# Attention contexts computed feature-major: values stationary, divided probabilities moved, head transposes dropped

### Which function is being tuned?

```python
q = split_heads(x @ wq + bq)
k = split_heads(x @ wk + bk)
v = split_heads(x @ wv + bv)
scores = jnp.einsum('bhqd,bhkd->bhqk', q, k) * scaling
scores = scores + attn_bias[:, None, :, :]
attn = jax.nn.softmax(scores, axis=-1)
ctx = jnp.einsum('bhij,bhjd->bhid', attn, v)
ctx = ctx.transpose(0, 2, 1, 3).reshape(b, n, d)
attn_out = ctx @ wo + bo
x = _rmsnorm(x + attn_out, alpha1, gamma1)
ff = jax.nn.silu(x @ w1 + b1) @ w2 + b2
x = _rmsnorm(x + ff, alpha2, gamma2)
```

### What does the change do?

The heads' features are laid out anew. Values are kept in slots of 64 features for each parity `s` of a head: slots 0 to 2 hold one whole head (48 features) and zeros, slots 3 to 5 hold zeros and a third (16 features) of the fourth head. With values stationary and probabilities moved, a product gives contexts with features on partitions; two accumulate into each result (whole head, and part of the fourth), in two halves with a wait (`c_half`) between them. The softmax's sums and the division are now done on the probabilities ahead of their transpose. The transposes of heads go, both tiles' contexts are in one run at chunk 8 (before: 5 and 7), and the transposes of probabilities are at chunks 5 and 6 (before: 3 and 4).

```diff
-DV = DH + 2
-CTX_FEATURE = np.array([(2 * j + s) * DH + r for s in range(2) for j in range(PAIRS) for r in range(DH)])
+SLOTS = 2 * KC
+V_FEATURE = np.array([(2 * j + s) * DH + r for s in range(2) for j in range(PAIRS) for r in range(DH)])
+CTX_FEATURE = np.array([f for c in range(KC) for s in range(2)
+                        for f in [*range((2 * c + s) * DH, (2 * c + s + 1) * DH),
+                                  *range((2 * KC + 1 - s) * DH + c * PART, (2 * KC + 1 - s) * DH + (c + 1) * PART)]])
...
-        v = scratch[:, S_V:S_SWAP].rearrange("p (t h d) -> p t h d", t=TILES, d=DV)
-        v_swap = scratch[:, S_SWAP:S_END].rearrange("p (t j d) -> p t j d", t=TILES, d=DV)
+        v = scratch[:, S_V:S_SWAP].rearrange("p (t s m d) -> p t s m d", t=TILES, s=2, d=HALF)
+        v_swap = scratch[:, S_SWAP:S_END].rearrange("p (t m d) -> p t m d", t=TILES, d=HALF)
...
-        mixed = work[:, 1:3, 0:PAIRS * DV].rearrange("p b (j d) -> p b j d", d=DV)
-        turned = [work[:, b, 0:D].rearrange("p (k n) -> p k n", n=P) for b in (0, 3)]
+        mixed = [work[:, 2 * t:2 * t + 2, 0:KC * NODES].rearrange("p g (k n) -> p g k n", n=NODES) for t in range(TILES)]
...
-                    sp.dma_start(v_swap[own, t, :, :], v[other, t, s * PAIRS:(s + 1) * PAIRS, :])\
+                    sp.dma_start(v_swap[own, t, :, :], v[other, t, s, :, :])\
...
             def transpose_probs(a, f, t):
-                pe.wait_ge(s_exp.sem, s_exp.upto(a, t))
+                pe.wait_ge(s_scaled.sem, s_scaled.upto(a, t))
...
-            def contexts(a, t):
-                pe.wait_ge(pT_copied.sem, pT_copied.upto(a, t))
-                pe.wait_ge(v_swapped[t].sem, v_swapped[t].upto(a))
-                if t == 0:
-                    pe.wait_ge(s_biased.sem, s_biased.upto(a, 1))
-                else:
-                    pe.wait_ge(c_scaled.sem, c_scaled.upto(a, 0))
+            def contexts(a):
+                for t in range(TILES):
+                    pe.wait_ge(pT_copied.sem, pT_copied.upto(a, t))
+                    pe.wait_ge(v_swapped[t].sem, v_swapped[t].upto(a))
                 pe.sem_inc(passed_pe, 1)
-                for j in range(PAIRS):
-                    for s in range(2):
-                        keys_of = slice(s * NODES, (s + 1) * NODES)
-                        for g in range(2):
-                            lanes = slice(g * NODES, (g + 1) * NODES)
-                            values_of = v[keys_of, t, s * PAIRS + j, :] if s == g else v_swap[keys_of, t, j, :]
-                            mm = pe.matmul(work[lanes, 1 + s, j * DV:(j + 1) * DV], probT[keys_of, t, j, lanes], values_of,
-                                           start=True, stop=True)
-                mm.then_inc(c_ready.sem, 1)
-
-            def transpose_heads(a, t):
-                pe.wait_ge(c_scaled.sem, c_scaled.upto(a, t))
-                for k in range(KC):
-                    mm = pe.transpose(turned[t][:, k, :], heads_out[:, t, k * P:(k + 1) * P], idn[:, :])
-                mm.then_inc(cT_ready.sem, 1)
+
+                for last in range(2):
+                    for t in range(TILES):
+                        if last:
+                            pe.wait_ge(c_half.sem, c_half.upto(a, t))
+                            pe.sem_inc(passed_pe, 1)
+                        for c in range(KC):
+                            for part in range(2):
+                                g = last if part == 0 else 1 - last
+                                for r in range(2):
+                                    s = r if part == 0 else 1 - r
+                                    rows_ = slice(s * NODES, (s + 1) * NODES)
+                                    m = part * KC + c
+                                    values_of = v[rows_, t, s, m, :] if s == g else v_swap[rows_, t, m, :]
+                                    mm = pe.matmul(mixed[t][r * HALF:(r + 1) * HALF, g, c, :], values_of,
+                                                   probT[rows_, t, KC if part else c, g * NODES:(g + 1) * NODES],
+                                                   start=(not last and c == 0), stop=(last == 1 and c == KC - 1))
+                        mm.then_inc(c_ready.sem if last else c_half.sem, 1)
...
-                        if c == 3:
+                        if c == 5:
                             transpose_probs(a, f, 0)
-                        if c == 4:
+                        if c == 6:
                             transpose_probs(a, f, 1)
-                        if c == 5:
-                            contexts(a, 0)
-                        if c == 7:
-                            transpose_heads(a, 0)
-                            contexts(a, 1)
-                        if c == 9:
-                            transpose_heads(a, 1)
+                        if c == 8:
+                            contexts(a)
...
             def copy_values(a, t):
...
-                dve.tensor_tensor(v[:, t, :, 0:DH], work[:, 2 + t, 0:D].rearrange("p (h d) -> p h d", d=DH),
-                                  row[:, R_BV, :].rearrange("p (h d) -> p h d", d=DH), ALU.add).then_inc(v_copied.sem, 1)
+                value, bias = (b.rearrange("p (s f) -> p s f", s=2) for b in (work[:, 2 + t, 0:D], row[:, R_BV, :]))
+                for part, first, size in ((0, 0, DH), (1, DH, PART)):
+                    which = slice(part * KC * DH, part * KC * DH + KC * size)
+                    ins = dve.tensor_tensor(v[:, t, :, part * KC:(part + 1) * KC, first:first + size],
+                                            value[:, :, which].rearrange("p s (c d) -> p s c d", d=size),
+                                            bias[:, :, which].rearrange("p s (c d) -> p s c d", d=size), ALU.add)
+                ins.then_inc(v_copied.sem, 1)
...
-            def scale_heads(a, t):
-                dve.wait_ge(c_ready.sem, c_ready.upto(a, t))
-                dve.wait_ge(cT_ready.sem, cT_ready.upto(a - 1, t))
-                dve.reciprocal(share[:, t, :].rearrange("p (b j) -> p b j", b=2), mixed[:, :, :, DH]).then_inc(c_share.sem, 1)
-                dve.wait_ge(c_share.sem, c_share.upto(a, t))
-                dve.tensor_tensor(heads_out[:, t, :].rearrange("p (b j d) -> p b j d", b=2, d=DH), mixed[:, :, :, 0:DH],
-                                  share[:, t, :].rearrange("p (b j) -> p b j", b=2)[:, :, :, None]
-                                  .broadcast_to([P, 2, PAIRS, DH]), ALU.mult).then_inc(c_scaled.sem, 1)
+            def softmax_sum(a, t):
+                dve.wait_ge(s_exp.sem, s_exp.upto(a, t))
+                dve.tensor_reduce(share[:, t, :], prob[:, t, :, :], AX_X, ALU.add).then_inc(s_sum.sem, 1)
+
+            def softmax_scale(a, t):
+                dve.wait_ge(s_sum.sem, s_sum.upto(a, t))
+                dve.reciprocal(share[:, t, :], share[:, t, :]).then_inc(s_share.sem, 1)
+                dve.wait_ge(s_share.sem, s_share.upto(a, t))
+                dve.tensor_tensor(prob[:, t, :, :], prob[:, t, :, :],
+                                  share[:, t, :, None].broadcast_to([P, HEADS, NODES]), ALU.mult).then_inc(s_scaled.sem, 1)
...
                         if c == 0:
                             softmax_shift(a, 1)
-                        if c == 6:
-                            scale_heads(a, 0)
-                        if c == 8:
+                        if c == 1:
+                            softmax_sum(a, 0)
+                        if c == 2:
+                            softmax_scale(a, 0)
+                        if c == 3:
+                            softmax_sum(a, 1)
+                        if c == 4:
+                            softmax_scale(a, 1)
+                        if c == 10:
                             left_heads(a, 0)
-                            scale_heads(a, 1)
-                        if c == 10:
+                        if c == 11:
                             left_heads(a, 1)
```

More of the change, by code:

```diff
@@ L64 @@
 S_V = max(S_FREE, W1 // 2 * 2 * D)
-S_SWAP = S_V + TILES * HEADS * DV
-S_END = S_SWAP + TILES * PAIRS * DV
+S_SWAP = S_V + TILES * 2 * SLOTS * HALF
+S_END = S_SWAP + TILES * SLOTS * HALF
 SCRATCH = max(S_END, G_PIECES * 2 * D)
@@ L139, in attention_block @@
         probT = scratch[:, S_PROBT:S_FREE].rearrange("p (t j n) -> p t j n", t=TILES, n=P)
-        v = scratch[:, S_V:S_SWAP].rearrange("p (t h d) -> p t h d", t=TILES, d=DV)
-        v_swap = scratch[:, S_SWAP:S_END].rearrange("p (t j d) -> p t j d", t=TILES, d=DV)
+        v = scratch[:, S_V:S_SWAP].rearrange("p (t s m d) -> p t s m d", t=TILES, s=2, d=HALF)
+        v_swap = scratch[:, S_SWAP:S_END].rearrange("p (t m d) -> p t m d", t=TILES, d=HALF)
         peak = sb("peak", [P, TILES, HEADS])
         share = sb("share", [P, TILES, HEADS])
-        heads_out = sb("heads_out", [P, TILES, D])
         ctxT_hi = sb("ctxT_hi", [P, KC, STEP], F32R)
@@ L214, in attention_block @@
         pT_copied = sig("pT_copied", TILES)
+        c_half = sig("c_half", TILES)
         c_ready = sig("c_ready", TILES)
```

(31 more changed lines are left out.)

### What did one profiled run look like?

The page is one execution under the profiler, slowest core; times in us unless marked ns, Lnnn a source line. Parts: engine busy times, 40 slices in busy tenths (PEclk is TensorE's granted clock), DMA queues, the critical chain, the costliest instruction groups (busy, mean ns, idle before and its releaser), DMA issues. The chain is left out here.

```text
span 2355.6 us, 60628 instructions
## 1 busy us (share of the span) xinstructions
PE 2255.4 (96%) x20928; PEld 2119.0 (90%) x20928; DVE 1553.3 (66%) x3458; ACT 1138.9 (48%) x2748; POOL 637.5 (27%) x868
## 2 busy tenths in 40 slices
PE   5999999999999999999999996699999999999995
PEld 4999999999999999999999996689888988888894
DVE  5656656656656656666666654477777777777774
ACT  4555555555555555555555553234333433333342
POOL 0212212212212212212212211144434444443443
PEclk8999999999999999999999998799999999999997
DMA  5011111111111111111111102222322322232221
GB/s 182 26 33 31 35 32 31 35 32 31 35 32 31 35 32 31 35 32 31 35 32 31 35 26 74 70 69 83 90 76 75 94 77 75 79 93 76 75 85 55
DMA packets 118085, 127.84 MB, mean 54 GB/s; under 512 B 36128, under 2 KB 114336, under 8 KB 117792
## 3 DMA queue, kind: packets, MB, share of 16 engines
q1 hardware_dynamic: 118048, 127.36, 18.6%
HBM read 70.43 MB, written 25.17 MB: 41 GB/s over the span
## 5 line engine op out<-in xcount | busy, mean ns | idle before, releaser
L1120 PE MATMUL g_banks<-g_w_hi,g_hT_hi 128*128 128x384 f32 x1152 | 405.7, 352 | 11.9 <-issue 11.9
L743 DVE SCALAR_TENSOR_TENSOR gate<-tanh,half 128x256 f32<-128x256 f32 x384 | 163.2, 425 | 368.4 <-ACT tanh L578 365.3
L1120 PE MATMUL g_banks<-g_w_lo,g_hT_hi 128*128 128x384 f32 x1152 | 391.5, 340 | 0.0
L1120 PE MATMUL g_banks<-g_w_hi,g_hT_lo 128*128 128x384 f32 x1152 | 391.1, 340 | 0.0
L335 PE MATMUL hidden<-x1T_hi,w_hi 128*128 128x256 f32 x1152 | 345.1, 300 | 2.1 <-DVE x1T_lo L735 2.1
L576 ACT ACTIVATE half<-hidden,col 128x256 f32<-128x256 f32 x384 | 182.1, 474 | 316.7 <-PE hidden L335 316.6
L335 PE MATMUL hidden<-x1T_hi,w_lo 128*128 128x256 f32 x1152 | 323.7, 281 | 0.0
L335 PE MATMUL hidden<-x1T_lo,w_hi 128*128 128x256 f32 x1152 | 322.5, 280 | 0.0
L841 POOL TENSOR_SCALAR power<-power 128x2 f32<-128x2 f32 x64 | 14.1, 220 | 1067.2 <-ACT squares L564 1067.2
L468 PE MATMUL y<-w_hi,h_lo 128*128 128x384 f32 x768 | 259.2, 338 | 0.0
L468 PE MATMUL y<-w_hi,h_hi 128*128 128x384 f32 x768 | 258.9, 337 | 0.0
(11 more groups left out here) (143 smaller groups left out, 5224.8 us busy)
## 6 DMA issues: line engine op xcount, KB each, us to landing
g_acc<-g_itself SPq DMA_DIRECT2D x256, 96.0 KB, 2.1
xT_in<-in_xT SPq DMA_DIRECT2D x32, 384.0 KB, 3.1
x_in<-in_x SPq DMA_DIRECT2D x32, 384.0 KB, 3.0
mid<-normed SPq DMA_DIRECT2D x32, 384.0 KB, 2.5
g_m_in<-mid SPq DMA_DIRECT2D x32, 384.0 KB, 3.3
g_m_res<-mid SPq DMA_DIRECT2D x32, 384.0 KB, 3.8
out<-g_result SPq DMA_DIRECT2D x32, 384.0 KB, 2.5
scratch<-scratch SPq DMA_DIRECT2D x128, 50.0 KB, 1.9
```

What stands on the lines that cost most here:

```text
L743: dve.scalar_tensor_tensor(out=gate[:, c % 2, :], in0=tanh[:, c % 2, :], scalar=1.0, in1=half[:, c % 2, :], op0=ALU.add, op1=ALU.mult).the ...
L1120: mm = pe.matmul(banks[:, 3 + n % 3, 0:D], x[:, k, t * P:(t + 1) * P], w[:, r + k, :], start=(q == 0), stop=(q == len(terms) - 1))
```

### How fast was the old version?

| | us |
|---|---|
| median of 3 runs | 2355.22 (2354.67 to 2356.86) |
| profiled execution, its own time | 2357.37 |
| its span in the trace | 2355.6 |
| TensorE (PE) busy | 2255.4 (96%) |
| VectorE (DVE) busy | 1553.3 (66%) |
| ScalarE (ACT) busy | 1138.9 (48%) |
| GpSimd (POOL) busy | 637.5 (27%) |
| `hidden<-x1T_hi,w_lo`, mean of one product | 0.281 |

### Faster or slower?

About level: a run takes 0.40% less time than it did.

The kernel after the change takes 2346.47 us (median of 6 runs, 2344.20 to 2347.73), the kernel before 2355.17 us (6 runs): a ratio of 0.9960, 95% interval 0.9949 to 0.9971, so 8.7 us less. The profiled execution has a span of 2345.9 us, 9.7 us less.

A forecast was written before the change was run, and what follows sets the result against it. TensorE was taken to bound the attention stage; terms of -0.20, -0.20, +0.10 and +0.05 us made -0.25 to -0.3 us a step, times 32 about -9 us, giving 2,346 us, range 2,334 to 2,360.

The forecast's parts named there:

- TensorE bounds the step: Attention stage, 32 steps of about 42 us: TensorE busy 41.81 of 42.00 us, VectorE 27.14, so TensorE's time decides.
- Contexts and transposes, 1.78 us to 1.58 us: Attention step: two context runs of 32 records and six head transposes become one run of 96 records, 0.20 us less.
- both waits on the half-finished contexts: New context run in each attention step: the two waits may add 0.05 us.
- Two interruptions fewer, 0.2 us: Attention step, large products behind short runs: two interruptions fewer save another 0.2 us a step, as an estimate.
- The divided value copy, 0.1 us given back: Attention step: value copy becomes two instructions; second tile's scores, already waiting 0.19 us for it, lose 0.1 us.
- The sum a step, 0.25 to 0.3 us less: Each attention step: -0.20 - 0.20 + 0.10 + 0.05 us, times 32 about -9 us.
- The strongest way to the other side, a context run of 2.3 us: Context run: half-runs wait for draining and group mixing loses overlap; kernel about 2,369 us; slower was given 0.13.
- VectorE's 1.7 us more a step: Attention step: more VectorE work for sums and scaling, some 1.7 us; 15 us idle, so none reaches the end.

### Why was the prediction right in its total, and where its terms were off?

The prediction was 2,346 us, and 2346.47 us was measured. Main cause: the attention stage is bound by TensorE, and the change takes 0.42 us of TensorE time off each step of 44.20 us, 31 times, because the six transposes of heads go and three interruptions of the large products (runs of small products between those of the feed-forward layer) become one. This outweighs the 64 records of contexts that grow to 96. A step is the distance between the transposes of x1, the input of the feed-forward layer, of two passes of the loop.

The interruptions show what each part is worth. The transposes made up 0.33 us of one and the whole 0.34 us of another, 0.67 us. From the last large product ahead to the second one behind, a run of 96 records takes 2.11 us and a run of 32 takes 1.10 us; 0.29 us of each are there without any run. So the new run costs 1.82 us, and the two old context runs alone cost 2 x 0.81 = 1.62 us: 0.20 us back. The divided value copy gives another 0.08 us back. That leaves 0.39 us of the 0.42 us.

Three runs show it. With only the transposes of heads taken out of the kernel before, the step fell by 0.42 us, to 43.79 us. That this is the step of the whole change (43.78 us) is a coincidence: the last three transposes gave back only 0.07 of their 0.34 us there, because without them TensorE met VectorE's scaling too late. With the new contexts cut into two runs, the same records and nothing else, it rose by 0.28 us, to 44.06 us. With all parts of the old kernel moved one chunk later it stayed at 44.19 us, so their place gained nothing.

**TensorE bounds the step: right.** It is busy 43.53 of 43.80 us after the change, and the only engine that its products are seen waiting for in the loop is VectorE, 0.27 us a step ahead of one run of scores. The prediction took the step for about 42 us; it was 44.2 us, which enters no term.

**Contexts and transposes, 1.78 us to 1.58 us: right way, 0.08 us small.** The new run of 96 records takes 742.08 - 740.46 = 1.62 us, both waits on the half-finished contexts included; 1.58 us and 0.05 us for those waits had been forecast. The old parts were 0.12 us dearer than the forecast 1.78 us: two runs of 0.62 us and transposes of 743.51 - 743.10 = 0.41 us and 748.70 - 748.45 = 0.25 us, 1.90 us in all. The term that was mis-sized is the price of a transpose: the 0.09 us were taken from four that stood ahead of large products, and the three ahead of the short context products cost 0.41 / 3 = 0.14 us each.

**Two interruptions fewer, 0.2 us: right.** The three old interruptions cost 2.29 us in all and the new one 1.82 us. Ahead of and behind their small products that is 2.29 - 1.90 = 0.39 us and 1.82 - 1.62 = 0.20 us lost. The difference is 0.19 us. The forecast was an estimate from how long the first product behind a short run is shown; the lost time lies there (0.10 us) and, for a run of contexts, 0.10 us ahead of it too.

**The divided value copy, 0.1 us given back: right, a little high.** The wait of the second tile's scores grew from 0.19 to 0.27 us, and the two score runs took 0.08 us more. With a single copy the wait was 0.20 us, and the step 0.04 us shorter.

**The sum a step, 0.25 to 0.3 us less: too small.** It was 0.42 us: 0.47 less, 0.08 more, and 0.03 us less that no interruption shows. Over the 31 passes with both attention and feed-forward that is 13.1 us, against the forecast 9 us.

**The first pass: missing, and it hid the error.** No feed-forward layer runs there, and VectorE's queue is full of the low parts of late weights. At chunk 11 the low part of the second tile's heads stands behind a piece of weights and ends at 48.28 + 0.55 = 48.83 us; before the change it was ahead of that piece and ended at 46.74 + 0.55 = 47.29 us. The output products start 1.55 us later. They also run longer at the low clock. The granted clock goes from half (1.2 GHz) to full speed (2.4 GHz) at 50.88 us before the change (0.56 of full speed in the window from 50 to 51 us is 12% of it at the high level), 3.45 us after those products began at 47.43 us. After the change it is 53.72 us, 4.74 us after their start at 48.98 us. The windows of a microsecond, before and then after (the last but two number is the granted clock):

```profile
50.00:51.00 1.00, 1.00 (x5) 1.00 (x4) 0.31 (x1) 0.00 (x0) 0.00 (x0) 0.56 0.00 0
51.00:52.00 1.00, 1.00 (x7) 1.00 (x7) 0.25 (x1) 0.62 (x2) 0.00 (x0) 1.00 0.00 0
```

```profile
52.00:53.00 1.00, 1.00 (x5) 1.00 (x5) 0.56 (x1) 0.18 (x1) 0.00 (x0) 0.50 0.00 0
53.00:54.00 1.00, 1.00 (x5) 1.00 (x4) 0.00 (x0) 0.44 (x2) 0.00 (x0) 0.64 0.03 8
```

Until then the products start 0.32 us apart, afterwards 0.17 us; there are nine such long distances before the change and thirteen after it, 4 x 0.15 = 0.6 us, which makes the other 0.65 us of 2.20 us. With the low part one chunk earlier in the first pass alone, 1.5 us came back, but not these 0.65 us: the output products began at 47.50 us, nearly as before the change, but the clock rose only at 52.28 us (0.86 of full speed in the window from 52 to 53 us). So the later start alone doesn't account for the later clock. TensorE had been idle for 2.25 us ahead of the output products before the change, for 4.67 us after it and for 3.72 us with the earlier low part; what sets the moment of the rise stays open.

**The balance.** 2.2 us more in the first pass and 13.1 us less in the loop make 10.9 us less at the end of the attention. What lies behind that, the last feed-forward layer and the graph block, which the change doesn't touch, took 1.2 us more in the profiled execution (928.1 against 926.9 us). In the six runs of the experiments it took 924.7 to 928.7 us, whatever had been edited, which is the spread of single executions. In all the span fell by 9.7 us and the medians by 8.7 us. The predicted total was met by luck: two errors offset each other, a gain a step that was 0.12 to 0.17 us too small and a first pass that was left out. Its direction and its main mechanism were right.

**The strongest way to the other side, a context run of 2.3 us: did not come.** The prediction's rival was that the second half of the contexts waits until the first has drained. It hardly does: the 96 records take 1.62 us to the next large product, less than two separate runs of 48 in the same order (2 x 0.86 us). The Trainium skill, "TensorEngine Tiling (Array Packing)", The Solution, splits the array in this case into "4 independent tiles" of 64x64. By that, the trace agrees: a record lasts 0.22 us, and 96 of them, in the new order of row and column groups, fit into 1.69 us, one each 0.015 us, as did those of the runs of 32 and 48.

**VectorE's 1.7 us more a step: harmless, as forecast.** The forecast's own terms, 2 x (0.68 + 0.68) - 2 x 0.56, make 1.6 us. VectorE's busy time rose by 43.8 / 32 = 1.4 us a step, and in the loop only the value copy shows as something that TensorE waited for.

### What carries over to other kernels?

Where TensorE is the bound, count its interruptions as well as its products: one more run of small products between large ones, with the same records in all, cost 0.28 us a step here, so one run of 96 records cost only 0.20 us more than two runs of 32. Price every term from start to start between large products, neighbours included. When small products are taken out, ask whether they had covered a wait: here three transposes had, and 0.27 us of their 0.34 us stayed. And look at the first pass of a pipeline by itself: an instruction put later in a loop where it is free may stand behind start-up work there.

### What did the runs show of the hardware that was not expected?

- A bare semaphore increment among TensorE's large products cost nothing: the products around it stayed 0.18 and 0.12 us apart, and the step was 43.76 us against 43.78 us. The trace records it 2.61 us ahead of the product behind it.
- A wait for VectorE's result that was met 0.05 us after the next weight load was due made that load 0.33 us late, and the products behind it 0.33 and 0.23 us apart in place of 0.17 and 0.12 us. Three transposes in its place, which had to wait for the same result, came 0.18 us behind the last large product, without delay.
- The large product behind a run of 64x64 tiles starts 0.15 us after the last record of the run, where the records start 0.015 us apart on average, and the next one comes 0.10 us late again (0.22 us in place of 0.12 us), although no wait is shown at either.
- Three transposes of 128x128 took 0.25 us to the start of a large product behind them and 0.41 us to the start of a run of 64x64 tiles.
